# Layer 1 of a graph network: half of a sixteen-fold sum moved from TensorE to VectorE

### What is the reference?

```python
R = relu(abs_distances[:, None] @ w1 + b1) @ w2 + b2      # 384 numbers for each edge
Y = spherical_harmonics(rel_vec)
Fj = features[src]                                        # 8 scalars and 8 vectors of 3
# for each of 8 scalar and 8 vector outputs: a sum over the 8 scalar and 8 vector
# inputs (sixteen products) of a weight from R and a feature coupled with Y
...
# the messages of all edges are added to the rows of their dst nodes
```

### What does the change do?

VectorE, having made the products of a group, signals `c_full`, waits for it, and adds slices 8 to 15 of `prod` to slices 0 to 7 in place; then it signals `c_prod`. TensorE sums slices 0 to 7 alone. ScalarE, which waits until the products have read `rsb`, `fd` and `fk`, waits for `c_full` instead of `c_prod`.

```diff
             def radial_3(g):
-                wait(act, c_prod, g)
+                wait(act, c_full, g)
...
             def sums(g):
                 pe.wait_ge(c_prod, g + 1)
                 wait(pe, c_scal, g - 1)
-                for v in range(16):
+                for v in range(8):
                     ins = pe.matmul(psum[3 + g % 2][:, 0:40 * U].rearrange("p (t u) -> p t u", t=U), ident[:, :], prod[g % 2][:, :, v, :],
-                                    start=v == 0, stop=v == 15)
+                                    start=v == 0, stop=v == 7)
                 ins.then_inc(c_sum, 1)
...
                 for i in range(3):
                     ins = dve.tensor_tensor(prod[h][:, :, :, 16 + 8 * i:24 + 8 * i], rsb[:, :, :, 16:24],
                                             fk[h][:, :, i, :, :].rearrange("p t a v -> p t (a v)").unsqueeze(3).broadcast_to([P, U, 16, 8]), ALU.mult)
-                ins.then_inc(c_prod, 1)
+                ins.then_inc(c_full, 1)
+                dve.wait_ge(c_full, g + 1)
+                dve.tensor_tensor(prod[h][:, :, 0:8, :], prod[h][:, :, 0:8, :], prod[h][:, :, 8:16, :], ALU.add).then_inc(c_prod, 1)
```

More of the change, by code:

```diff
@@ L245, in gnn_kernel @@
         c_feat, c_kp, c_fk, c_ht, c_r, c_rsb = sem("c_feat"), sem("c_kp"), sem("c_fk"), sem("c_ht"), sem("c_r"), sem("c_rsb")
-        c_prod, c_sum, c_scal, c_pay, c_mm, c_msg = sem("c_prod"), sem("c_sum"), sem("c_scal"), sem("c_pay"), sem("c_mm"), sem("c_msg")
+        c_full, c_prod, c_sum, c_scal, c_pay, c_mm, c_msg = sem("c_full"), sem("c_prod"), sem("c_sum"), sem("c_scal"), sem("c_pay"), sem("c_mm"), sem("c_msg")
         z_pw, z_kr, z_away, z_oh, z_mm = ring(sem, "z_pw", 6), sem("z_kr"), sem("z_away"), sem("z_oh"), sem("z_mm")
@@ L630, in features_3 @@
                 act_copy(act, feat5[h][:, :, :, 3:5], vec[:, :, :, 0:2])
-                wait(act, c_prod, g - 1)
+                wait(act, c_full, g - 1)
                 act_copy(act, fd[h][:, :, 0, :], rows_1[:, :, 0:8])
```

### What did one profiled run look like?

How to read it: one execution, slowest core, us unless ns; L and a number is a source line. 1 busy time by engine, 2 the same in 40 slices (tenths; PEclk the granted TensorE clock), 3 DMA queues, 4 the chain that set the end, 5 groups by cost and what they waited for, 6 DMA issues and landing times.

```text
span 2102.4 us, 24832 instructions
## 1 busy us (share of the span) xinstructions
PE 1392.5 (66%) x6454; PEld 1053.4 (50%) x6454; DVE 1094.4 (52%) x3111; ACT 683.4 (33%) x1738; POOL 1257.5 (60%) x1315
## 2 busy tenths in 40 slices
PE   6994344445551566544431669999779999998664
PEld 4773233334441344444330546666447777776553
DVE  9676323222220233544431555777736777776565
ACT  0340001111110122000000976666534444442785
POOL 5235777777777577777776103333378888780343
PEclk8995556665555899766665999999969999998676
DMA  1000111111111677655532554555323333333675
GB/s 30 5 7 20 31 33 34 34 33 33 35 33 34 178 206 211 169 141 143 139 89 75 151 138 123 156 157 155 108 49 97 94 85 89 96 97 83 166 193 140
DMA packets 330298, 204.64 MB, mean 97 GB/s; under 512 B 32299, under 2 KB 318704, under 8 KB 330160
## 3 DMA queue, kind: packets, MB, share of 16 engines
q1 hardware_dynamic: 269008, 140.38, 25.3%
q0 software_dynamic: 35280, 49.84, 8.4%
q10 hardware_dynamic: 25872, 12.85, 2.1%
HBM read 124.03 MB, written 78.92 MB: 97 GB/s over the span
## 4 chain that ended last, share of the span: by engine, by line
PE 36%; POOL 12%; issue 10%; DVE 5%; DMA 2%; ACT 1%; DVEq 1%; SPq 1%; ACTq 0%; POOLq 0%
PE bank L843 10%; POOL placed L444 6%; PE bank L813 6%; PE bank L836 6%; POOL gat L439 4%; DVE res L1035 3%; PE bank L768 3%; PE bank L806 2%; PE bank L770 2%; PE bank L852 2%; PE bank L804 2%; PE bank L820 2%; DMA out<-out 1%; ACT away L678 1%; POOL out L513 1%
## 5 line engine op out<-in xcount | busy, mean ns | idle before, releaser
L439 POOL DMA_INDIRECT gat<-in_x,key_i x392 | 398.4, 1016 | 202.7 <-issue 105.6
L444 POOL DMA_INDIRECT placed<-pay,pos_i x392 | 395.1, 1008 | 151.9 <-issue 133.5
L488 POOL DMA_INDIRECT gat<-x_d,src_i x196 | 254.9, 1301 | 59.1 <-issue 51.8
L930 DVE SCALAR_TENSOR_TENSOR junk<-iota,w_f,bank 128x196 f32<-128x196 f32 x392 | 148.5, 416 | 261.2 <-PE bank L731 254.5
L778 PE MATMUL bank<-woh,pw 128*128 128x128 f32 x784 | 149.4, 360 | 199.3 <-DVE woh L1014 137.2
L1035 DVE TENSOR_TENSOR res<-res,bank 128x128 f32 x588 | 168.6, 287 | 191.6 <-issue 62.8
L731 PE MATMUL bank<-base_sb,sel 98*128 98x196 f32 x784 | 253.0, 437 | 0.0
L778 PEld LDWEIGHTS bank<-woh,pw 128*128 128x128 f32 x784 | 134.1, 262 | 213.8 <-DVE woh L1014 143.4
L730 PE MATMUL bank<-oh,lower 128*128 128x196 bf16 x392 | 118.7, 303 | 153.2 <-ACT sel L53 150.6
L843 PE MATMUL bank<-prod,ident 128*128 128x280 f32 x896 | 218.0, 402 | 0.0
L843 PEld LDWEIGHTS bank<-prod,ident 128*128 128x128 f32 x896 | 171.5, 192 | 46.8 <-issue 0.6
(11 more groups left out here) (143 smaller groups left out, 2353.0 us busy)
## 6 DMA issues: line engine op xcount, KB each, us to landing
pw<-placed SPq DMA_DIRECT2D x588, 68.0 KB, 2.0
pw<-placed SPq DMA_DIRECT2D x98, 272.0 KB
xin<-in_x_t SPq DMA_DIRECT2D x98, 256.0 KB, 3.1
hot_d<-woh SPq DMA_DIRECT2D x49, 256.0 KB, 3.8
x_d<-res POOLq DMA_DIRECT2D x49, 256.0 KB, 3.8
oh<-hot_d SPq DMA_DIRECT2D x28, 448.0 KB, 4.1
placed<-pay SPq DMA_DIRECT2D x28, 448.0 KB, 5.5
out<-out ACTq DMA_DIRECT2D x49, 256.0 KB, 2.6
```

The lines of the kernel that those rows point to most:

```text
L439: pool.indirect_dma_start(gat[:, t, :], None, x, bass.IndirectOffsetOnAxis(ap=key_i[:, 1 - c, t:t + 1], axis=0)).then_inc(s_gat[c][t // CH ...
L444: pool.indirect_dma_start(placed[c].rearrange("t p r -> (t p) r"), bass.IndirectOffsetOnAxis(ap=pos_i[:, c, t:t + 1], axis=0), pay[i % 4][ ...
L488: pool.indirect_dma_start(gat1[g % 3][:, k, :], None, x1_d, bass.IndirectOffsetOnAxis(ap=src_i[:, t:t + 1], axis=0)).then_inc(c_gat[g % 3] ...
L930: dve.scalar_tensor_tensor(out=junk[n % 4][:, :], in0=iota[:, :], scalar=w_f[:, c, t:t + 1], in1=psum[4 + (n // 2) % 2][:, NW * (n % 2):NW ...
```

### How fast was the old version?

| what | value |
|---|---|
| median of 3 runs | 2106.7 us (2106.08 to 2107.99) |
| the profiled execution: its time, its span | 2105.53 us, 2102.4 us |
| mean granted TensorE clock | 0.788 |
| first and last sums of layer 1 start at | 1557.1 us, 1929.0 us |
| 1600 to 1650 us (layer 1), busy of 50 us | PE 50.00, VectorE 36.98, ScalarE 20.96, GpSimd 40.09; granted clock 1.00 |
| 1950 to 2000 us (last stage), busy of 50 us | PE 32.16, VectorE 31.47, ScalarE 39.80, GpSimd 18.14; granted clock 0.64 |
| L843 MATMUL, 128 x 280, x896 | 218.0 us busy, mean 402 ns |
| L1035 additions to `res`, x588 | 168.6 us busy, mean 287 ns |

### Did it help?

Run time went up by 2.1%.

The changed kernel takes 2151.85 us (median of 9 runs, 2149.91 us the lowest) against 2106.69 us before (10 runs), a ratio of 1.0213 with a 95% interval of 1.0203 to 1.0224. That is 45 us more, where 21 us were forecast. One of the nine runs came out at 2251.88 us with a lower mean granted clock (0.634, the others 0.75 to 0.76), and isn't part of the ratio.

What follows compares the result with a forecast made beforehand. With TensorE relieved, VectorE (13.5 to 14.2 us) and GpSimd (14.2 to 14.9 us) were to bound layer 1: 14.4 us per group, 0.75 us more, times 28 is +21 us; 2106.7 + 21 = 2128 us, range 2110 to 2158.

Steps and rivals of the forecast that it cites:

- TensorE bounds layer 1, and half its sums can go: Layer 1, TensorE: busy without a gap for 13.63 us per group; halving its 7.59 us of sums takes off 3.8 us.
- VectorE: 11.0 us of work, 2.5 us for the addition and a gap of 0.7 us make 14.2 us: Layer 1, VectorE per group: 11.0 us of work plus 2.5 us addition, 13.5 us without the second gap, 14.2 with it.
- GpSimd: 13.1 us, and 1.1 to 1.8 us more because the addition holds it up, make 14.2 to 14.9 us: Layer 1, GpSimd per group: 13.1 us filled, plus 1.1 to 1.8 us as the addition lengthens its work: 14.2 to 14.9.
- The clock would fall, and the slack would take it: TensorE, busy about 9.8 of 14.4 us, may get a lower clock; slack absorbs most, but the range stretches upwards.
- The way to "not slower": Layer 1: VectorE's second gap closes, GpSimd has no gather under the addition; 13.5 us per group, 2103 us in all.

### Why the direction was right and the size wrong

The kernel became slower, as forecast, by 45 us where 21 us had been forecast.

**TensorE bounds layer 1, and half its sums can go.** Right. It was busy for the whole 13.63 us of a group, and afterwards it stood idle part of the time (40 to 45 of every 50 us busy from 1600 to 1900 us, at a lower clock). With the eight matmuls put back as repeats, behind the same addition, the kernel took 2155.15 us against 2151.85 us: what the change takes from TensorE is worth next to nothing, because behind the addition VectorE and GpSimd both need longer than TensorE.

**VectorE: 11.0 us of work, 2.5 us for the addition and a gap of 0.7 us make 14.2 us.** Nearly right. The addition undisturbed is 2.49 us, and the gap of 0.70 us ahead of the additions to `res` stayed in most groups. With the addition's second operand in PSUM (and so the upper eight products left out of the sums), where it holds nobody up, the kernel took 2127.92 us: 21 us of the 45 us are VectorE's longer work. Halving that addition took off 32.7 us more (2095.21 us), 1.17 us per group, by which the addition itself got shorter. The period was 14.54 us there, since GpSimd's multiplications of the features sometimes stretched the products from 3.09 to 3.82 us.

**GpSimd: 13.1 us, and 1.1 to 1.8 us more because the addition holds it up, make 14.2 to 14.9 us.** This is the term that was mis-sized. The mechanism was the right one, but the hold-up was taken from how gathers are lengthened beside the products, on average over 5.1 us of separate operations. The addition is one operation of 2240 elements that meets one multiplication of 0.48 us and makes it 2.73 us: 2.25 us in each group. 13.1 + 2.25 = 15.35 us, and the stage took 15.37 us per group on average. The forecast was 0.75 us more per group than before; it became 15.37 - 13.77 = 1.60 us more. The 0.85 us between them, over 28 groups, are 24 us, the whole miss. With four gathers per group in place of seven (the other three tiles keep older rows), which relieves GpSimd alone, the kernel took 2133.22 us, 18.6 us less.

**VectorE and GpSimd were summed apart, as if the longer one alone counted.** They are coupled, and in both directions: the addition holds up the multiplication, the multiplication lengthens the addition from 2.49 to 2.81 us, and VectorE then waits 0.81 us for GpSimd's next multiplication. So the conflict sits on both engines that could have set the period.

**The clock would fall, and the slack would take it.** Right. The granted clock in layer 1 went from 1.00 to between 0.81 and 0.86; with the eight matmuls put back it was 0.94 in a stretch where it had been 0.81, and the time didn't drop.

**The way to "not slower".** It was VectorE at 13.5 us with GpSimd untouched, 2103 us. The gap of 0.7 us stayed in most groups, and in 26 of 28 groups GpSimd had work under the addition: in 21 the multiplication, in the other five a gather of 3.06 to 3.22 us. Something like it exists with half the work. An addition of 1120 elements with the second operand in PSUM (four slices, the upper eight products left out of the sums) took 2095.21 us, and one of the same size with both operands in SBUF (slices 12 to 15 left out) 2118.18 us, where the kernel before took 2107.98 us.

The main cause of the slowdown is thus the addition's cost on two other engines, of which GpSimd filled 13.1 us and VectorE worked 11.0 us of the 13.63 us before, and not TensorE: about half is its 2.49 us on VectorE (2106.7 to 2127.92 us), about half that it reads two operands from SBUF and holds GpSimd up for 2.25 us per group (2127.92 to 2151.85 us). Moved behind the next group's feature reduction, where it meets the gathers, the addition cost about the same, 2148.52 us; there a gather lost 1.45 us, and part of the time went into waits on the way over TensorE's later sums.

### What carries over to other kernels?

Before work is moved off the engine that bounds a stage, add up the occupied time of every other engine per round, with the gaps that are their own: here it was 13.1 and 11.0 us beside 13.63 us, so at most half a microsecond was to be won and 2.5 us were spent. Where VectorE and GpSimd are both busy, look for GpSimd instructions that are longer beside VectorE's operations on two SBUF tensors than away from them, and charge a new such operation to both engines: of 2.49 us, GpSimd lost 2.25 us here where a multiplication met it, and 1.45 us where a gather did. An average over other operations, as in the forecast, hides this.

### What did the runs show of the hardware?

An operation of VectorE with both inputs in SBUF and a multiplication on GpSimd hold each other up. Beside the addition of 2240 elements a multiplication of 0.48 us became 2.73 us, and the addition went from 2.49 to 2.81 us; with 1120 elements it was 1.56 us, and 1.32 to 1.64 us for the addition. With the second input in PSUM the multiplication stayed at 0.48 us beside the addition at either size. By the Trainium skill, SBUF — State Buffer, "Who interferes with whom", "A DVE instruction with two SBUF inputs contends with a GpSimd instruction that reads SBUF", and one with at most one SBUF input outside the two-port modes doesn't; the trace agrees, with 2.73 us in the first case and 0.48 us in the second.

The same section of the Trainium skill reports a probe in which `tensor_tensor` didn't stall a DMA, and gives as the reason, marked as inferred, that generating descriptors needs the write interface alone. Here the measurement differs: an indirect gather of 0.94 to 0.99 us took 2.41 us beside the addition with two SBUF inputs (the addition itself stayed at 2.48 us), and 0.95 to 0.99 us beside the one with an input in PSUM (timeline of the kernel with the full addition and its second operand in PSUM):

```profile
1725.04 2.49 DVE L1127 TENSOR_TENSOR prod<-prod,bank 128x2240 f32<-128x2240 f32 x1
...
1725.49 0.99 POOL L488 DMA_INDIRECT gat<-x_d,src_i  x1
...
1726.79 0.95 POOL L488 DMA_INDIRECT gat<-x_d,src_i  x1 [0.30 <-issue]
```

So for these gathers, whose row numbers (`src_i`) lie in SBUF, the conflict counts too. Whether it is the reading of the row numbers that is held up, no run here shows.
